# Last unit and end of a gated graph layer: where the last two groups are finished, and on which engine

## What was changed

In unit 31 the contexts of group 14 come one projection earlier on PE, and the layer norm of group 14 is finished there: its `affine` on DVE and POOL and the first `residual` are in that step, ahead of the softmax of unit 31 in the order of both engines. In the last step DVE puts the other residuals of group 14 among the operations of that softmax. ACT makes the whole `final_apply` of group 14 and that of q = 2, 3 of group 15, as scale and bias; DVE makes the bias with a new small operation (`final_shift`). Group 15 is normalised into `x_res` in place of `y_out`.

```diff
--- before.py
+++ after.py
@@ -99,6 +99,7 @@
         fmv = sb("fmv", [P, G, 2])
         fvar = sb("fvar", [P, G])
         rstd = sb("rstd", [P, G])
+        fshift = sb("fshift", [P, G])
         def bank(name):
@@ -171,6 +172,8 @@
         dve_fmv = sem("dve_fmv")
         dve_fvar = sem("dve_fvar")
         dve_out = sem("dve_out")
+        dve_fshift = sem("dve_fshift")
+        act_out = sem("act_out")
         pool_vlo = sem("pool_vlo")
         pool_e = sem("pool_e")
         pool_elo = sem("pool_elo")
@@ -202,6 +205,9 @@
         def final_of(k):
             return group_of(k - 2) if k >= 2 and layer_of(k - 2) == 1 else None
+
+        def out_buf(g):
+            return x_res if g == NG - 1 else y_out
         def late(k):
@@ -307,12 +313,18 @@
                 if (k + 2) // 2 + 2 < NG + 2:
                     load_x((k + 2) // 2 + 2)
                 if g is not None:
-                    sp.wait_ge(dve_out, 4 * (g + 1))
+                    if g == NG - 2:
+                        sp.wait_ge(act_out, 4)
+                    else:
+                        sp.wait_ge(dve_out, 4 * (g + 1))
                     sp.dma_start(out_g[g], y_out[:, :, :]).then_inc(d_out, 16)
-            for q in (0, 2):
-                sp.wait_ge(dve_out, 4 * (NG - 1) + q + 2)
-                sp.dma_start(out_g[NG - 1][:, q:q + 2, :], y_out[:, q:q + 2, :]).then_inc(d_out, 16)
+
+            z = out_buf(NG - 1)
+            sp.wait_ge(dve_out, 4 * (NG - 2) + 2)
+            sp.dma_start(out_g[NG - 1][:, 0:2, :], z[:, 0:2, :]).then_inc(d_out, 16)
+            sp.wait_ge(act_out, 6)
+            sp.dma_start(out_g[NG - 1][:, 2:4, :], z[:, 2:4, :]).then_inc(d_out, 16)
             sp.wait_ge(d_out, 16 * (NG + 2))
         @block.tensor
@@ -432,11 +444,9 @@
                     values(0)
                     projection(0)
                     projection(1)
-                    projection(2)
-                    for q in range(KC):
+                    for q in range(G):
                         context(q)
-                        projection(3 + q)
-                    context(3)
+                        projection(2 + q)
                     values(1)
                     for q in range(G):
                         scores(q, (0, 1, 2))
@@ -548,6 +558,14 @@
                     nc.scalar.activation(c_sb[pb][:, q, 0:H], c_sb[pb][:, q, 0:H], ACT.Identity,
                                          bias=shift[:, q:q + 1], scale=gain[:, q:q + 1])\
                         .then_inc(act_norm, 1)
+
+                def final_apply(q, g):
+
+                    need(act, dve_fshift, g - (NG - 2) + 1)
+                    if g == NG - 2 and q == 0:
+                        act.wait_ge(d_out, 16 * (NG - 1))
+                    nc.scalar.activation(out_buf(g)[:, q, :], c_sb[unit_of(g, 1) % 2][:, q, 0:H], ACT.Identity,
+                                         bias=fshift[:, q:q + 1], scale=rstd[:, q:q + 1]).then_inc(act_out, 1)
                 def h_next(c):
@@ -598,18 +616,23 @@
                     e_high(1)
                     if this:
                         n_high(1)
-                        n_high(2)
+                        for q in range(G):
+                            c_copy(q)
+                            n_high(2 + q)
+                        normalize(2)
+                        normalize(3)
+                        v_high(1)
                     else:
                         v_high(2)
                         v_high(3)
-                    for q in range(G):
-                        c_copy(q)
-                        if this and q < KC:
-                            n_high(3 + q)
-                    if this:
-                        v_high(1)
-                    normalize(2)
-                    normalize(3)
+                        for q in range(G):
+                            c_copy(q)
+                        normalize(2)
+                        normalize(3)
+                        for q in range(G):
+                            final_apply(q, NG - 2)
+                        for q in (2, 3):
+                            final_apply(q, NG - 1)
                     return
                 if before:
                     exponent(0)
@@ -769,6 +792,8 @@
                     x_of = x_res if g < NG - 2 else x_in[g % 2]
                     if q == 0 and g < NG - 2:
                         need(dve, d_xres, 16 * (g + 1))
+                    elif q == 0:
+                        need(dve, d_x[g % 2], x_loads(g + 2))
                     if q < 2:
                         need(dve, dve_z, 2 * g + q + 1)
                     else:
@@ -787,12 +812,18 @@
                         .then_inc(dve_fvar, 1)
                 def final_apply(q, g):
-                    if q == 0:
+                    if q == 0 and g < NG - 2:
                         need(dve, pool_rstd, g + 1)
                         need(dve, d_out, 16 * (g + 1))
-                    nc.vector.tensor_scalar(y_out[:, q, :], c_sb[unit_of(g, 1) % 2][:, q, 0:H],
+                    nc.vector.tensor_scalar(out_buf(g)[:, q, :], c_sb[unit_of(g, 1) % 2][:, q, 0:H],
                                             fmv[:, q, 0:1], rstd[:, q:q + 1], ALU.subtract, ALU.mult)\
                         .then_inc(dve_out, 1)
+
+                def final_shift(g):
+                    need(dve, pool_rstd, g + 1)
+                    need(dve, act_out, 4 * (g - NG + 2))
+                    nc.vector.scalar_tensor_tensor(fshift[:, :], fmv[:, :, 0], -1.0, rstd[:, :],
+                                                   ALU.mult, ALU.mult).then_inc(dve_fshift, 1)
                 def h_split(c):
                     g = group_of(k + 1)
@@ -843,50 +874,50 @@
                     wlin_lo_parts(0)
                     w_lo_part(0, 0, c_sb[1][:, 0:KC, 0:H])
                     dve.wait_ge(d_bias, 16)
-                if not after:
+                if k == NU - 1:
                     masked(0)
-                    if this:
-                        v_bias(0)
+                    v_bias(0)
                     masked(1)
-                    if this:
-                        for o in range(3):
-                            n_low(o)
-                        for q in range(KC):
-                            stats(q)
-                            n_low(3 + q)
-                        stats(3)
-                        aggregate()
-                        v_bias(1)
-                        centre(0)
-                        centre(1)
-                        layernorm_scalars()
-                    else:
-                        v_bias(2)
-                        v_bias(3)
-                        affine(0, final)
-                        affine(1, final)
-                        residual(0, final)
-                        residual(1, final)
-                        for q in range(G):
-                            stats(q)
-                        aggregate()
-                        centre(0)
-                        centre(1)
-                        layernorm_scalars()
-                        affine(0, normed)
-                        affine(1, normed)
-                        residual(2, final)
-                        residual(3, final)
-                        final_scalars(final)
-                        residual(0, normed)
-                        residual(1, normed)
-                        for q in range(G):
-                            final_apply(q, final)
-                        residual(2, normed)
-                        residual(3, normed)
-                        final_scalars(normed)
-                        for q in range(G):
-                            final_apply(q, normed)
+                    n_low(0)
+                    n_low(1)
+                    for q in range(KC):
+                        stats(q)
+                        n_low(2 + q)
+                    stats(3)
+                    aggregate()
+                    centre(0)
+                    centre(1)
+                    n_low(5)
+                    layernorm_scalars()
+                    affine(0, normed)
+                    affine(1, normed)
+                    v_bias(1)
+                    residual(0, normed)
+                    return
+                if k == NU:
+                    masked(0)
+                    masked(1)
+                    v_bias(2)
+                    residual(1, final)
+                    v_bias(3)
+                    residual(2, final)
+                    residual(3, final)
+                    final_scalars(final)
+                    for q in range(G):
+                        stats(q)
+                    aggregate()
+                    centre(0)
+                    centre(1)
+                    layernorm_scalars()
+                    affine(0, normed)
+                    affine(1, normed)
+                    final_shift(final)
+                    for q in range(G):
+                        residual(q, normed)
+                    final_scalars(normed)
```

(40 more changed lines are left out.)

## What the kernel has to compute

```python
h = x                                        # (64, 128, 384); adj is (64, 128, 128)
for l in range(2):
    u_left  = (h @ (h @ W_left[l].T).mT)  / sqrt(384)
    u_right = (h @ (h @ W_right[l].T).mT) / sqrt(384)
    u = u_left * triu(adj) + u_right * triu(adj, 1).mT
    e = exp(u) * adj
    attention = e / (e.sum(axis=2) + 1e-10)
    ctx = attention @ (h @ W_lin[l].T + b_lin[l])
    h = relu((ctx - mean) / (std + 1e-3) * ln_a[l] + ln_b[l])
z = x + h
out = (z - mean(z)) / sqrt(var(z) + 1e-5)
```

## Baseline

| | us |
|---|---|
| median of 3 runs (lowest to highest) | 889.28 (889.28 to 890.53) |
| the profiled execution, its own time | 889.81 |
| its span in the trace | 887.8 |
| busy: PE, PEld | 848.2 (96%), 758.4 (85%) |
| busy: DVE, ACT, POOL | 655.4 (74%), 412.0 (46%), 391.3 (44%) |
| 850 to 860: busy PE, DVE, ACT, POOL | 10.00, 7.06, 3.89, 4.27 |
| 860 to 870: busy PE, DVE, ACT, POOL | 2.78, 9.57, 2.99, 8.39 |
| 870 to 880: busy PE, DVE, ACT, POOL | 0.00, 9.76, 1.31, 5.33 |
| 880 to 888: busy PE, DVE, ACT, POOL | 0.00, 3.35, 0.00, 1.02 |

### One profiled run, no edit

One profiled execution on the slowest core, in us unless ns is written; L12 is line 12 of the kernel. 1 busy time (PEld: TensorE's weight loads), 2 busy tenths in 40 slices (PEclk: granted clock), 3 DMA queues, 4 the chain that ended last, 5 costly groups with the idle time before them and its releaser, 6 DMA issues.

```text
span 887.8 us, 13301 instructions
## 1 busy us (share of the span) xinstructions
PE 848.2 (96%) x4654; PEld 758.4 (85%) x4654; DVE 655.4 (74%) x1405; ACT 412.0 (46%) x764; POOL 391.3 (44%) x409
## 2 busy tenths in 40 slices
PE   7699999999999999999999999999999999999980
PEld 6499998889899888989888898888989888899870
DVE  3466587876778777677887767788676877757677
ACT  3345444544444554444454444545444455544440
POOL 0234343363643445363354635335364433637244
PEclk9799999999999999999999999999999999999995
DMA  8430203113040301303131130312204030120001
GB/s 242 107 84 13 48 13 107 25 38 82 13 119 13 107 13 49 83 13 110 23 82 37 47 85 13 108 24 65 55 15 117 13 107 13 39 81 1 36 0 71
DMA packets 94801, 51.31 MB, mean 58 GB/s; under 512 B 67216, under 2 KB 94480, under 8 KB 94736
## 3 DMA queue, kind: packets, MB, share of 16 engines
q1 hardware_dynamic: 94736, 50.48, 21.3%
HBM read 37.88 MB, written 12.58 MB: 57 GB/s over the span
## 4 chain that ended last, share of the span: by engine, by line
PE 81%; DVE 10%; ACT 4%; SPq 2%; issue 2%; DMA 1%; POOL 0%; POOLq 0%; DVEq 0%
PE ps_n L322 13%; PE ps_n L324 13%; PE ps_n L323 13%; PE ps_v L322 7%; PE ps_v L324 7%; PE ps_v L323 7%; PE ps_u L322 5%; PE ps_u L324 4%; PE ps_u L323 4%; PE ps_c L322 3%; PE ps_c L324 2%; PE ps_c L323 2%; DVE c_sb L758 2%; DVE shift L744 1%; PE ps_t L414 1%
## 5 line engine op out<-in xcount | busy, mean ns | idle before, releaser
L1004 POOL TENSOR_TENSOR v_lo<-vb,v_hi 128x384 fp32r<-128x384 f32 x128 | 127.3, 995 | 166.1 <-ACT v_hi L529 141.5
L718 DVE TENSOR_TENSOR n_lo<-ps_n,n_hi 128x512 fp32r<-128x512 f32 x192 | 131.8, 687 | 86.4 <-ACT n_hi L541 84.9
L541 ACT ACTIVATE n_hi<-ps_n 128x512 fp32r<-128x512 f32 x192 | 114.4, 596 | 173.6 <-PE ps_n L324 173.6
L712 DVE TENSOR_TENSOR vb<-ps_v,b_bc 128x384 f32<-128x384 f32 x128 | 71.0, 555 | 89.2 <-PE ps_v L324 61.1
L322 PE MATMUL ps_v<-wlinT_hi,hT_hi 128*128 128x384 f32 x384 | 129.7, 338 | 2.2 <-DVE wlinT_lo L673 1.9
L324 PE MATMUL ps_v<-wlinT_hi,hT_lo 128*128 128x384 f32 x384 | 129.3, 337 | 0.0
L323 PE MATMUL ps_v<-wlinT_lo,hT_hi 128*128 128x384 f32 x384 | 129.3, 337 | 0.0
L1015 POOL TENSOR_TENSOR std<-mv,half 128x4 f32<-128x4 f32 x32 | 39.2, 1226 | 203.1 <-DVE mv L733 203.1
L322 PE MATMUL ps_n<-hT_hi,wL_hi 128*128 128x512 f32 x288 | 117.1, 407 | 8.9 <-DVE n_lo L718 8.9
L529 ACT ACTIVATE v_hi<-vb 128x384 fp32r<-128x384 f32 x128 | 66.4, 520 | 115.7 <-DVE vb L712 114.4
L324 PE MATMUL ps_n<-hT_hi,wL_lo 128*128 128x512 f32 x288 | 114.3, 397 | 0.0
(11 more groups left out here) (114 smaller groups left out, 1746.1 us busy)
## 6 DMA issues: line engine op xcount, KB each, us to landing
x_in<-in_x_dram SPq DMA_DIRECT2D x60, 192.0 KB, 3.9
out_dram<-y_out SPq DMA_DIRECT2D x15, 768.0 KB, 3.7
x_res<-in_x_dram SPq DMA_DIRECT2D x14, 768.0 KB, 4.4
adj_in<-in_adj_dram SPq DMA_DIRECT2D x16, 256.0 KB, 2.8
adjT<-in_adj_dram SPq DMA_DIRECT2D x64, 64.0 KB, 2.3
x_in<-in_x_dram SPq DMA_DIRECT2D x3, 768.0 KB, 4.5
c_sb<-in_L_gnn_W_left_dram SPq DMA_DIRECT2D x2, 576.0 KB, 6.5
y_out<-in_L_gnn_W_right_dram SPq DMA_DIRECT2D x2, 576.0 KB, 8.1
```

The source lines that it names most:

```text
L541: nc.scalar.activation(n_hi[:, ch, :, side, :], ps_n[o % 2][:, :].rearrange("p (q i) -> p q i", q=G), ACT.Copy).then_inc(act_nhi, 1)
L712: nc.vector.tensor_tensor(vb[:, q % 2, :], ps_v[q % 2][:, 0:H], b_bc[:, layer_of(n), :], ALU.add).then_inc(dve_vb, 1)
L718: nc.vector.tensor_tensor(n_lo[:, ch, :, side, :], ps_n[o % 2][:, :].rearrange("p (q i) -> p q i", q=G), n_hi[:, ch, :, side, :].bitcast(F32),
L1004: nc.gpsimd.tensor_tensor(v_lo[n % 2][:, q, 0:H], vb[:, q % 2, :], v_hi[n % 2][:, q, 0:H].bitcast(F32), ALU.subtract)\
```

## Forecast, written ahead of the run

From about 861 us, group 15's last statistics on DVE and DVE's work from there to the last normalisation set the end, not PE; 4.6 us gained less 0.5 us lost gives -4.1 us: 885.2 us, between 883.7 and 887.1.

## Measured

Run time went down by 0.52%.

The changed kernel takes 885.02 us (883.92 to 885.26, five runs) against 889.28 us before: a ratio of 0.9948, 95% interval 0.9933 to 0.9962, 4.3 us less. The profiled execution took 884.95 us, its span is 883.2 us.

What follows compares the result with a forecast made beforehand.

Steps and rivals of the forecast that it cites:

- The first step: DVE's stretch before the last normalisation: 5.9 us of group 14's work leave, a shift and wait come in, 4.6 us left.
- The second step: POOL's group 14 affines ahead of the softmax: mask product 2.5 us late, group 15's statistics about 868.4, 0.5 us lost.
- the earlier context: Ahead of POOL's group 14 affines: scale ready some 2 us earlier by an estimate, POOL starting at about 854.3.
- the end behind the last variance: Last normalisation, half on ACT at 0.65 us each, costs about what four on DVE cost.
- The strongest way to a slower kernel: DVE and POOL together stretch group 14's affines to twice 1.09 us: mask product some 7 us late, about 890.5 us.

## Afterwards

### Why the prediction was right

Predicted were 885.2 us, by a sum of -4.1 us; measured were 885.02 us, -4.3 us.

The main cause: VectorE's queue between the layer norm shift of the last group (15) and its last variance set the end of the kernel before, and the work of the group before it (14) was taken out of that queue. This stretch fell from 11.74 to 7.33 us, 4.41 us less, and everything else changed by 0.4 us at most. Each half of the change alone shows its share. Moving only the normalisation to ScalarE took 2.1 us off (889.62 to 887.56 us); keeping the early finish but leaving all normalisation on VectorE took 2.6 us off (889.62 to 887.02 us). There was a rival: the profile's chain of waits in the kernel before goes through GpSimd's last affine of group 15, which stood behind the reciprocal deviation of group 14. In the kernel before it was worth nothing: with the reciprocal deviation put behind that affine, the affine ended 2.95 us earlier by the two traces and the kernel took 889.51 us against 889.62.

Step by step:

- The first step: 5.9 us of VectorE's work leave the stretch; a shift of 0.2 us and a wait of about 1 us, where the last residual meets GpSimd's last affine at about 875.3, come in; 4.6 us remain (the terms as written make 4.7). Measured were 4.41 us, and the limit was where it was expected: GpSimd's last affine ended at 875.54 and the last residual started at 875.57. But the wait there is only 0.16 us, because VectorE lost most of that time on its way. Before, the first residual in the stretch took 1.35 us where others of its shape took 0.55, since it ran into GpSimd's multiply. That residual left, but the multiply stayed, and the next VectorE operation ran into it: the new shift took 0.95 us, and 0.16 us when it ran a second time at 878.47. Two residuals beside GpSimd's affines took 0.77 and 0.62 us. So about 1.4 us came in, where 1.2 to 1.3 us had been forecast. By these rows a faster shift would only have made the wait for GpSimd longer; no run tested that.
- The second step: GpSimd's affines ahead of the softmax are mostly covered. This was right in its outcome, and partly by luck. Four operations took 853.74 to 857.99, 4.25 us, against 4.4 us expected. Counted from a common point ahead of the change, the mask product started 1.95 us later (2.5 us expected) and the last low part of v ended 1.62 us later; then TensorE's lower clock, which the prediction had not foreseen, took about 0.55 us back (last section). The context was thus 2.17 us later, and the slack that VectorE's work on group 14 had left ahead of its statistics, put at 2 us, covered it: the last statistics ended 0.03 us later, where 0.5 us had been set aside. The shift came 0.25 us later, nearly all of it an idle time of 0.27 us within VectorE's own scalar steps, whose cause is open.
- What made room for it was the earlier context, which the prediction put at some 2 us by an estimate; counted from the common point the scale came 2.41 us earlier. With the contexts put back behind the third projection the changed kernel takes 887.43 us: 2.4 us, more than half of the gain, are gone, and the stretch behind the shift is the same 7.33 us. Without the reorder on TensorE the early finish still pays, by 2.2 us against 889.62, but the softmax and the statistics behind it come 2.14 us later.
- That the end behind the last variance costs the same: 6.03 us against 6.16. ScalarE's two normalisations take 1.30 us, VectorE's two 0.86 us beside them, and the four on VectorE took 1.65 us; the shift and its hand-over use up most of the difference. No run tried group 15's separate output buffer alone, but it explains none of this by the rows: before, the store of group 14 was issued at 879.10 and landed 3.6 us later, ahead of the reciprocal deviation that the last normalisation waited for (882.90).
- The strongest way to a slower kernel that had been named, the affines of group 14 stretched to twice 1.09 us by VectorE and GpSimd working at once, did not come: they took 1.12, 1.22, 0.87 and 0.93 us.

### What to carry to other kernels

At the end of a pipelined kernel, list the in-order queue of the engine that is busy to the last, and move out what belongs to earlier work, into a place where that engine or another waits; then ask which queue the moved work lands ahead of. A chain of waits that goes through another engine and then shows a long "issue" may be pointing at the wrong engine: look at who reads that engine's result, and when. Here the chain went through GpSimd's last affine in both kernels; before, its reader came 1.97 us after it (878.08 and 880.05) and GpSimd's order was worth nothing, and after the change the reader came 0.03 us after it, so GpSimd is the next limit by these rows. When a removed operation's row is far longer than its usual time, look for a wait on a neighbour in the surplus: the next operation can inherit it, as the shift did here (0.95 us against 0.16).

### What the runs showed of the hardware

VectorE and GpSimd held each other up: here each waited until the other's instruction had ended. The 128x4 shift started at 870.98 and ended at 871.93, GpSimd's multiply ran from 870.82 to 871.91; the same shift took 0.16 us with GpSimd idle. Then GpSimd's add started at 871.99 beside a residual on VectorE that ended at 872.40, and took 1.27 us, where such an add took 0.86 us in the kernel before beside VectorE's statistics. The Trainium skill, "SBUF — State Buffer", section "SBUF: two separate sides", says that the two engines share a port pair as an exclusive lock: where a VectorE instruction has two inputs in SBUF and a GpSimd instruction reads SBUF, the one that starts first holds it for its whole instruction and the other is blocked. This trace agrees, with 0.95 us against 0.16 us for one shape.

The other surprise is TensorE's clock at the end. In these views of the changed kernel and then of the kernel before, a line is a stretch (us, length, busy time of each engine, granted clock, DMA share, GB/s), and the first of the two stretches in each view is TensorE's idle time ahead of the last two contexts:

```profile
862.40:864.30 1.90, 0.00 (x0) 0.00 (x0) 1.83 (x7) 1.34 (x4) 1.90 (x3) 1.00 0.00 0
864.30:866.50 2.20, 2.13 (x6) 1.49 (x6) 2.12 (x6) 0.49 (x1) 1.78 (x2) 0.55 0.00 0
```

```profile
861.50:862.70 1.20, 0.00 (x0) 0.03 (x1) 1.20 (x2) 0.61 (x2) 1.20 (x2) 1.00 0.00 0
862.70:864.70 2.00, 1.52 (x6) 0.92 (x6) 1.97 (x4) 0.55 (x2) 2.00 (x2) 0.98 0.00 0
```

One matmul of each second stretch, in the same order:

```profile
865.62 0.53 PE L335 MATMUL ps_t<-v_lo,e_hi 128*128 128x386 f32 x1
```

```profile
864.10 0.34 PE L323 MATMUL ps_t<-v_lo,e_hi 128*128 128x386 f32 x1
```

In the changed kernel TensorE is idle for 1.94 us before these contexts, and was for 0.87 us before the two ahead of them; the granted clock of their stretch is 0.55, so most of it ran at 1.2 GHz, and a 128x386 matmul took 0.53 us. In the kernel before the idle time was 1.45 us, the clock 0.98, near 2.4 GHz, and the same matmul took 0.34 us. The idle time alone does not tell when the clock falls: in the kernel before with only GpSimd's order changed, TensorE was idle for 1.46 us, nearly the same, and yet three of its last six matmuls took 0.53 to 0.56 us. From the end of the last low part of v to the end of the last copy of the context it is 1.93 us after and 1.38 us before. That 0.55 us lies ahead of the fourth statistics, for which VectorE waits 0.42 us: about 0.4 us that the change could still gain at the higher clock, by an estimate from these rows that no run here tested.
